# Routed experts: both input norms from one pass of statistics, biases one unit ahead, groups of batches 2,3,3 / 3,4,1 / 3,4,1

**Profile.** One profiled execution on the slowest core, in us unless ns is written; L12 is line 12 of the kernel. 1 busy time (PEld: TensorE's weight loads), 2 busy tenths in 40 slices (PEclk: granted clock), 3 DMA queues, 4 the chain that ended last, 5 costly groups with the idle time before them and its releaser, 6 DMA issues. The chain is left out here.

```text
span 5376.0 us, 170938 instructions
## 1 busy us (share of the span) xinstructions
PE 4021.1 (75%) x68260; PEld 3209.2 (60%) x68260; DVE 3002.9 (56%) x8193; ACT 1756.5 (33%) x3981; POOL 2678.7 (50%) x3024
## 2 busy tenths in 40 slices
PE   4779863573068888988888899888896579288493
PEld 2534443563047777777777777777774379277493
DVE  5822276654556565555556555655565644388723
ACT  4722231452023333333333333333332135111062
POOL 2310016514446665666666666666664241477643
PEclk8889986896579999999999999999997789699796
DMA  0030002563000000000000000000000146000152
GB/s 21 2 132 0 3 18 82 167 189 111 20 14 13 10 13 10 13 10 13 10 13 10 13 10 13 10 13 10 10 13 8 54 169 229 27 1 1 59 190 86
DMA packets 126212, 240.32 MB, mean 45 GB/s; under 512 B 24288, under 2 KB 60272, under 8 KB 123888
## 3 DMA queue, kind: packets, MB, share of 16 engines
q1 hardware_dynamic: 95344, 171.55, 10.0%
q0 software_dynamic: 16384, 33.59, 2.1%
q10 hardware_dynamic: 13824, 25.17, 1.4%
HBM read 171.51 MB, written 58.72 MB: 43 GB/s over the span
## 5 line engine op out<-in xcount | busy, mean ns | idle before, releaser
L2595 POOL TENSOR_TENSOR e_kd<-e_kd,e_tail 128x512 f32<-128x512 f32 x325 | 369.4, 1137 | 574.4 <-PE psum L2702 561.5
L2732 PE MATMUL psum<-e_T,e_N 64*64 64x32 f32 x10400 | 405.1, 231 | 68.5 <-remote 64.5
L2732 PEld LDWEIGHTS psum<-e_T,e_N 64*64 64x64 f32 x10400 | 368.8, 147 | 120.3 <-issue 113.1
L2702 PE MATMUL psum<-e_kd,e_k 64*64 64x64 f32 x10400 | 415.8, 235 | 1.4 <-issue 1.1
L2702 PEld LDWEIGHTS psum<-e_kd,e_k 64*64 64x64 f32 x10400 | 368.3, 147 | 6.4 <-issue 0.5
L693 POOL DMA_INDIRECT rows_in<-xn,m_idx x256 | 261.3, 1021 | 187.4 <-DVE m_idx L1088 114.6
L703 POOL DMA_INDIRECT m_back<-m_rows_out,m_idx x256 | 250.2, 977 | 188.7 <-issue 115.5
L2753 PE MATMUL psum<-e_Z,e_TT 64*64 64x32 f32 x8320 | 299.6, 222 | 29.1 <-DVE e_Z L3105 22.3
L3105 DVE COPY e_Z<-psum 64x256 f32<-64x256 f32 x325 | 135.8, 418 | 307.2 <-PE psum L2732 306.2
L826 PE MATMUL psum<-m_rowsT,m_w 128*128 128x128 f32 x2176 | 292.9, 292 | 16.4 <-issue 10.6
L2753 PEld LDWEIGHTS psum<-e_Z,e_TT 64*64 64x64 f32 x8320 | 271.0, 136 | 51.6 <-issue 37.9
(11 more groups left out here) (466 smaller groups left out, 10726.4 us busy)
## 6 DMA issues: line engine op xcount, KB each, us to landing
m_w<-in_m_w SPq DMA_DIRECT2D x80, 516.0 KB, 5.7
m_w<-in_m_w SPq DMA_DIRECT2D x224, 129.0 KB, 2.6
m_rows<-rows_in SPq DMA_DIRECT2D x96, 256.0 KB, 4.1
m_rows_out<-m_out ACTq DMA_DIRECT2D x96, 256.0 KB, 2.3
e_w<-in_e_w SPq DMA_DIRECT2D x66, 321.0 KB, 2.9
m_w<-in_m_w SPq DMA_DIRECT2D x80, 259.0 KB, 3.8
rows_in<-xn SPq DMA_DIRECT2D x6, 2048.0 KB, 23.4
m_wd<-in_m_wd SPq DMA_DIRECT2D x3, 2048.0 KB, 8.4
```

Of the source, the lines that this page charges most:

```text
L2595: return g.tensor_tensor(both_odd(dst[:], m), both_odd(src[:], m), gate.unsqueeze(1).broadcast_to((P, 2, nb, m)), ALU.mult)
L2702: r = pe.matmul(c.psum[half(h), G_, chunk(u)], keys[half(h), chunk(u)], both_odd(gated[half(h), :, chunk(u)], 1 << l), start=True, stop=True)
L2732: r = pe.matmul(c.psum[half(1 - h), Z_, u * HC:(u + 1) * HC], N[half(h), l - 1, chunk(u)], even(T[half(h), chunk(u)], 1 << l), start=True, ...
```

**Old kernel.**

- time, median of 3: 5373.74 us (5370.87 to 5387.39)
- the profiled execution's own time: 5377.83 us, span 5376.0 us
- busy PE, DVE, ACT, POOL: 4021.1 (75%), 3002.9 (56%), 1756.5 (33%), 2678.7 us (50%)
- mean granted TensorE clock: 0.868 of full speed
- bytes moved: 240.32 MB, mean 45 GB/s

**Computes.**

```python
# first (32 experts, 4 taken), "m1"
t = rmsnorm(x) * scale ; combine = softmax weights of the top 4 logits, 0 elsewhere
h1 = einsum('th,efh->tef', t, w1) + b1 ; h = min(glu, 7) * sigmoid(1.702 glu) * (clip(lin) + 1)
out = x + einsum('tef,ehf->th', h * combine, w2) + combine @ b2
# second (8 experts, 2 taken, F = 512), "m2"
xn = rmsnorm(x, eps = finfo.eps) * ln_w
out = sum_e w_e * ((silu(xn @ W1a_e + b1a_e) * (xn @ W1b_e + b1b_e)) @ W2_e + b2_e)
# third (8 experts, 2 taken, F = 512), "m3"
xhat = (x - mean(x)) * rsqrt(var(x) + 1e-6) ; normed = xhat * gamma_e + beta_e
out = sum_e w_e * (relu(normed @ W1_e + b1_e) @ W2_e + b2_e + x)
```

**Modification.**

- Class Twice replaces the two chained norms. It takes mean and variance of x once, and has GpSimd compute two factors of them, that of the outer norm and that of both norms in one. y2 is then x scaled by the second factor; acc (the outer norm's value) is made from x as well, in m3 beside y2, in m1 only where the base is added, and in m2 not at all. All powers of all batches stand ahead of the first scatter on GpSimd, where they stood between the scatters.
- In m1 the bias terms (L1112) of unit u + 1 are made where those of unit u were; the first ones stand before the loop.
- m2 and m3 have groups of 3, 4, 1 batches instead of 3, 5, which makes 8, 10, 4 k's instead of 8, 12. In m1 the ring of rows goes from 6 to 4 and that of weights from 4 to 5.
- A new tuple, phase, says in which group's loop a group's batches are gathered, summed and finished; phase G means behind the loop. GpSimd's order of gathers and post-norm powers follows it.

```diff
@@ -522,9 +522,9 @@
 class Plan:
 
 
-    def __init__(self, E, topk, blk, relu, batches, ring, wring):
+    def __init__(self, E, topk, blk, relu, batches, phase, ring, wring):
         self.E, self.topk, self.blk, self.batches, self.ring, self.wring = E, topk, blk, batches, ring, wring
-        self.G = len(batches)
+        self.G, self.phase = len(batches), phase
         self.b0 = [sum(batches[:g]) for g in range(self.G + 1)]
         self.FC, self.BPS = UNITS // E, L // blk
         self.sb = [-(-((n * L * topk + E * (blk - 1)) // blk) // self.BPS) for n in batches]
@@ -539,9 +539,45 @@
         return max(g for g in range(self.G) if k >= self.k0[g])
 
 
-PLANS = {"m1": Plan(32, 4, 128, False, (2, 3, 3), 6, 4), "m2": Plan(8, 2, 128, False, (3, 5), 3, 3), "m3": Plan(8, 2, 128, True, (3, 5), 3, 4)}
+PLANS = {"m1": Plan(32, 4, 128, False, (2, 3, 3), (2, 3, 3), 4, 5), "m2": Plan(8, 2, 128, False, (3, 4, 1), (1, 2, 3), 3, 3),
+         "m3": Plan(8, 2, 128, True, (3, 4, 1), (1, 2, 3), 3, 4)}
 MOST = max(p.G for p in PLANS.values())
 ROWS = [max(p.sb[g] * L for p in PLANS.values() if g < p.G) for g in range(MOST)]
+
+
+class Twice:
+
+
+
+    def __init__(self, st, s, eps):
+        self.c, self.eps = st.c, eps
+        self.stats, self.mv = st.sb("twice_stats", [P, NT, 6]), st.sb("twice_mv", [P, NT, 2])
+        self.var, self.rstd = st.sb("twice_var", [P, NT, 2]), st.sb("twice_rstd", [P, NT, 2])
+        self.var_ready, self.rstd_ready = s("var_ready"), s("rstd_ready")
+
+    def dve_stats(self, v, ch, b):
+        for t in range(TB):
+            r = v.bn_stats(self.stats[:, b * TB + t, :], self.c.x[:, b * TB + t, :])
+        ch.link(r)
+        for t in range(TB):
+            r = v.bn_aggr(self.mv[:, b * TB + t, :], self.stats[:, b * TB + t, :])
+        r.then_inc(self.var_ready, 1)
+
+    def pool_rstd(self, g, ch, b):
+
+        at = slice(b * TB, (b + 1) * TB)
+        g.wait_ge(self.var_ready, b + 1)
+        g.tensor_scalar(self.var[:, at, 0], self.mv[:, at, 1], LN_EPS, None, ALU.add)
+        ch.link(g.tensor_scalar(self.var[:, at, 1], self.mv[:, at, 1], 1.0 + self.eps, LN_EPS * self.eps, ALU.mult, ALU.add))
+        g.tensor_tensor(self.rstd[:, at, :], self.var[:, at, :], self.c.mhalf[:, 0:2 * TB].rearrange("p (t a) -> p t a", a=2),
+                        ALU.pow).then_inc(self.rstd_ready, 1)
+
+    def dve_apply(self, v, b, to, which):
+        v.wait_ge(self.rstd_ready, b + 1)
+        for t in range(b * TB, (b + 1) * TB):
+            r = v.tensor_scalar(to[:, t, :], self.c.x[:, t, :], self.mv[:, t, 0:1], self.rstd[:, t, which:which + 1],
+                                ALU.subtract, ALU.mult)
+        return r
 
 
 def stage_routed(core, tag, inner, eps, residual, kind):
@@ -562,8 +598,7 @@
     thr, iblk = st.load("thr", [P, pl.most * BPS]), st.load("iblk", [P, max(blocks)])
     gamma = None if relu else st.load("gamma", [P, 1])
     wd = st.load("wd", [P, E, FC * D], 1)
-    n1 = [Norm(st, f"pre{i}", LN_EPS) for i in range(2)]
-    n2 = [Norm(st, f"inner{i}", eps, rms=(inner == "rms")) for i in range(2)]
+    norm = Twice(st, s, eps)
     post = Post(st)
     ones = st.sb("ones", [P, P])
     first_of = {t: st.sb(f"first_of{t}", [P, E, t]) for t in set(tiles)}
@@ -612,16 +647,28 @@
         return g, b - pl.b0[g]
 
     def last_logits(g):
-        return max(5 + 2 * (pl.batches[g + 2] - 1), 3 * pl.batches[g])
+        return max(3 + 2 * (pl.batches[g + 2] - 1), 3 * pl.batches[g])
 
     def at(g, tick):
 
         end = last_logits(g) + 7 if g + 2 < G else 3 * pl.batches[g]
         return pl.u0[g] + min(tick, tick * (pl.sb[g] * FC * 2 // 3) // end)
 
-    def at_collect(j):
-        n = pl.sb[G - 1] * FC
-        return pl.u0[G - 1] + n // 2 + j * ((n // 2 - 2) // pl.batches[0])
+    def at_collect(b):
+
+        g, j = where(b)
+        p = pl.phase[g]
+        if p == G:
+            return NU
+        n = pl.sb[p] * FC
+        if g and p == g + 1:
+            return pl.u0[p] + 5 * (j + 1) + 2
+        if p == g + 1:
+            return pl.u0[p] + n // 2 + j * ((n // 2 - 2) // pl.batches[g])
+        return pl.u0[p] + n // 4 + 4 * j
+
+    def in_loop(b):
+        return at_collect(b) + 1 < NU
 
     def sum_due(b):
 
@@ -669,33 +716,12 @@
             ch = Chain(g, core.lasting_sem("pool_chain"))
             ch.reset()
 
-            def powers(i):
-
-                b0, b1 = pl.b0[i], pl.b0[i + 1]
-                n1[b0 % 2].pool_rstd(g, ch)
-                yield
-                for b in range(b0, b1):
-                    if i < 2 and b + 1 < b1:
-                        n1[(b + 1) % 2].pool_rstd(g, ch)
-                        yield
-                    n2[b % 2].pool_rstd(g, ch)
-                    yield
-                    if i >= 2 and b + 1 < b1:
-                        n1[(b + 1) % 2].pool_rstd(g, ch)
-                        yield
-
-            def scatter(i, step):
-
+            def scatter(i):
                 g.wait_ge(idx_ready, i + 1)
-                beside = powers(i + 1) if i + 1 < G else iter(())
                 for n in range(tiles[i]):
                     for k in range(K):
                         g.indirect_dma_start(out=xs[i], out_offset=bass.IndirectOffsetOnAxis(ap=idx[i][:, n, k:k + 1], axis=0),
                                              in_=y2[:, pl.b0[i] * TB + n, :], in_offset=None).then_inc(scattered[i], 16)
-                        if (n * K + k) % step == step - 1:
-                            next(beside, None)
-                for _ in beside:
-                    pass
 
             def gather(i, j, tile):
                 n = j * TB + tile
@@ -713,34 +739,22 @@
                 if earlier:
                     g.wait_ge(summed, earlier[-1] + 1)
 
-            for _ in powers(0):
-                pass
+            for b in range(B):
+                norm.pool_rstd(g, ch, b)
             for i in range(G):
-                scatter(i, 2 if i == 0 else 6)
-                if i >= 2:
-                    for j in range(pl.batches[i - 2]):
-                        may_gather(i - 2, j)
-                        for tile in range(TB):
-                            gather(i - 2, j, tile)
-            waiting = list(range(pl.b0[1]))
-            if G >= 3:
-                for b in waiting:
+                scatter(i)
+            late = list(range(B))
+            for i in range(G):
+                while late and in_loop(late[0]) and pl.phase[where(late[0])[0]] <= i:
+                    late.pop(0)
                     post.pool(g, ch)
-                waiting = []
-            for j in range(pl.batches[G - 2]):
-                may_gather(G - 2, j)
-                for tile in range(TB):
-                    gather(G - 2, j, tile)
-            for b in waiting:
-                post.pool(g, ch)
-            late = list(range(pl.b0[1], B))
-            for j in range(pl.batches[G - 1]):
-                may_gather(G - 1, j)
-                for tile in range(TB):
-                    gather(G - 1, j, tile)
-                    if tile == 1 and late[0] < pl.b0[G - 1] + j:
-                        late.pop(0)
-                        post.pool(g, ch)
+                for j in range(pl.batches[i]):
+                    may_gather(i, j)
+                    for tile in range(TB):
+                        gather(i, j, tile)
+                        if tile == 2 and late[0] <= pl.b0[i] + j - (2 if glu7 else 1):
+                            late.pop(0)
+                            post.pool(g, ch)
             for b in late:
                 post.pool(g, ch)
 
@@ -875,9 +889,9 @@
                 if g + 2 < G:
                     for j in range(pl.batches[g + 2]):
                         b = pl.b0[g + 2] + j
-                        if u == at(g, 4 + 2 * j):
+                        if u == at(g, 2 + 2 * j):
                             turn(b)
-                        if u == at(g, 5 + 2 * j):
+                        if u == at(g, 3 + 2 * j):
                             logits(b)
                     if u == at(g, last_logits(g) + 3):
                         ranks(g + 2)
@@ -1006,21 +1020,13 @@
             ch = Chain(v, core.lasting_sem("dve_chain"))
             ch.reset()
 
-            def rows_of(b):
-                return lambda t: c.x[:, b * TB + t, :]
-
             def acc_of(b):
                 return lambda t: acc[:, b * TB + t, :]
 
-            def first(b):
-                n1[b % 2].dve_stats(v, ch, rows_of(b))
-
-            def second(b):
-                ch.link(n1[b % 2].dve_apply(v, acc_of(b), rows_of(b)))
-                n2[b % 2].dve_stats(v, ch, acc_of(b))
-
-            def third(b):
-                n2[b % 2].dve_apply(v, lambda t: y2[:, b * TB + t, :], acc_of(b)).then_inc(y_ready, 1)
+            def normed(b):
+                if relu:
+                    norm.dve_apply(v, b, acc, 0)
+                norm.dve_apply(v, b, y2, 1).then_inc(y_ready, 1)
 
             def route(g):
                 T = tiles[g]
@@ -1103,6 +1109,8 @@
```

(59 more changed lines are left out.)

**Forecast.** It took serial heads and tails, and in the first loop a VectorE-ScalarE ring, as limits. Terms of -105, -48 and -39 us sum to -192; a little off for gathers holding up VectorE gives 5190 us, range 5140 to 5250.

**After the run.** The edit saved 2.4% of the run time.

| | before | changed |
|---|---|---|
| time, median | 5374.98 us (5370.87 to 5387.39) | 5248.45 us (5240.04 to 5255.62) |
| ratio | | 0.976, 95% interval 0.9736 to 0.9785 |
| span of the profiled execution | 5376.0 us | 5253.4 us |
| bytes moved | 240.32 MB | 248.79 MB |

A forecast was written before the change was run, and what follows sets the result against it.

The forecast's parts named there:

- the 70 us of the first loop: First mixture's loop: biases a unit ahead open the VectorE-ScalarE ring, 5.75 to 4.5 us a unit, 56 x 1.25 = 70 us less.
- shorter norms: First mixture's loop: group 2's shorter norms inside it save some 10 us.
- The forecast's way to a slower kernel: All three loops: VectorE waits, powers queued behind gathers; first loop stays at 5.75 us a unit; near 5400 us, slower 0.02.
- finishing group 0 behind gathers: First mixture's loop: finishing group 0's two batches waits behind gathers, costing about 20 us.
- heads 25, 30 and 23 us shorter: Ahead of the three loops: 25 us less in the first; powers first start the others some 30 and 23 us earlier.
- tails 20, 45 and 31 us shorter: Behind the loops: first 20 us shorter, second about 45; for the third's 71 us tail, 40 us expected with gathers beside group 2's loop.
- two more k's, with 5 us of routing in the second: Second and third loops: two more k's each, at 11 and 7.58 us, cost +22 and +15 us, plus 5 us routing in the second.

**Why the gain came, and why it was a third smaller than forecast.**

The words used here: in the first mixture of experts a unit takes one k, four blocks of 128 rows of one expert each. TensorE turns (transposes) its rows and runs the up and the down product, ScalarE and VectorE do the activation, VectorE copies the result out. The second and third mixtures have four units for each k. GpSimd scatters rows to DRAM in the order of their experts, gathers the results back, and computes powers, the reciprocal square roots of the norms. A ring is a set of buffers that loads fill in turn. What stands ahead of the loop over units is its head, what stands behind it its tail. The batches go through in groups.

**The main cause of the gain.** The kernel went from 5374.98 to 5248.45 us because the serial ends of the three mixtures of experts got shorter: what stands ahead of their loops by 23, 29 and 22 us, and what stands behind them by 26, 40 and 38 us, 178 us in all, by the timelines of the two kernels. Against it the loops of the second and the third grew by 28 and 29 us. The loop of the first, 56 units long, stayed at 390.8 and 390.7 us. Of the shorter ends, the place of the powers (38 us) and the third group (74 us of tail, for 56 us of loop) were shown by taking them back alone; the rest is read from the timelines.

**How near the forecast was.** The forecast sum was 192 us less, 105 of them in the first mixture, 48 in the second and 39 in the third; measured were 49, 41 and 32 us less. The time fell 1.6 us inside the range (5140 to 5250 us) although the largest term of the sum, the 70 us of the first loop, did not come, and tails 9 us better than forecast helped. That the range held was luck in this respect.

**Step: the biases a unit ahead bring the first mixture's unit from 5.75 to 4.5 us, 70 us in all. This step failed.** The forecast saw VectorE and ScalarE wait for each other in a closed loop (its ring), the sigmoid for biases that stood behind the previous unit's work. This ring was real: in the kernel before, ScalarE waited 73.5 us of a stretch of 155 us for the biases, and in the changed one these waits are gone. But the same change cut the ring of row buffers from 6 to 4, and this stood in the diff and had no term in the sum. SyncE issues in program order, and its queue waited 58.6 of 155 us for down products ahead of weight loads: the load of rows for k + 4 stands behind the load of weights for k + 4, and that one waits for the down product of k - 1. TensorE wants the rows right behind the down product of k. One unit is then all that is left for the issue of four weight loads (1.88 us) and the landing of rows (3.8 us median). TensorE turned every second k's rows only after a wait of up to 4.4 us, 37 us in a stretch of 155, and the unit, taken over 18 of them in the middle of the loop, went from 5.89 to 6.67 us. The late rows cost more than the wait: behind it TensorE's granted clock was 0.50 (1.2 GHz) and an up product took 3.62 us, where it took 1.95 us at 1.00. With nothing altered but the row loads issued two turns earlier in SyncE's order, same buffers and bytes, the unit took 4.55 us and the kernel 5187.27 us, 61 us less than the changed one. The missing term is the load's lead: 62 us of the loop (390.7 to 328.8 us). With it, the price of the opened ring was well sized: 5.89 to 4.55 us a unit in that stretch, and 62 us for the whole loop against the forecast's 60 (70 for the ring, 10 for shorter norms, less 20 for waits behind gathers).

**The forecast's way to a slower kernel came in part.** It had VectorE wait behind gathers in all three loops, and the first loop stay at 5.75 us a unit because rows and weights come no faster, near 5400 us in all. The rows did come too late, and VectorE did wait in the first and the third loop. But heads and tails were 178 us shorter all the same, and the kernel took 5248.45 us.

**The rings of before would not have kept the gain either.** With 6 row buffers and 4 weight buffers in the changed kernel the time was 5247.35 us, the same: VectorE waited 52.1 of 155 us for weights, since a bias made a unit ahead asks for its buffer a unit ahead. The earlier biases alone, in the kernel before, gave 5357.25 us, ratio 0.9984 (0.9968 to 1.0), with the same wait of 50.1 us in 140. The move of the biases needs the fifth weight buffer, and the smaller row ring needs the earlier row loads: only with both did the unit fall under 5 us. Six row buffers with five weight buffers were not run.

**Where the loop's units went.** From the first copy out to the 21st, before and changed: 174.9 and 147.6 us (the shorter norms of group 2 are in here, not taken apart from the rest); from there to the 39th 106.1 and 120.1 us (the late rows); from there to the 56th 109.8 and 122.9 us (mainly the waits of the next step).

**Step: finishing group 0 behind gathers costs about 20 us in the first loop. Right in kind, 12 us in size.** The changed kernel's VectorE waits 10.67 us and, for the second batch, 12.29 us for a power on GpSimd (the reciprocal square root of the post norm) that stands behind twelve gathers. The first of the two:

```profile
1168.84 0.68 DVE L1157 COPY m_out<-psum 128x512 f32<-128x512 f32 x1
...
1181.93 1.17 DVE L157 TENSOR_SCALAR m_post_z<-xT,m_post_mv,m_post_rstd 128x128 f32<-128x128 f32 x4 [10.67 <-POOL m_post_rstd L146]
...
1186.47 0.68 DVE L1157 COPY m_out<-psum 128x512 f32<-128x512 f32 x1
```

This makes 17.6 us between two copies out, twice; in the kernel before it was 11.7 us, twice.

**Step: heads 25, 30 and 23 us shorter. Right: 22.9, 28.6 and 21.8 us.** With the powers of the pre norms put back between GpSimd's scatters the heads grew by 13.8, 11.2 and 12.8 us and the kernel took 5277.51 us. That is the place of the powers; the other half fits the shorter norm work (one pass over x instead of two, and fewer writes), but was not isolated.

**Step: tails 20, 45 and 31 us shorter. Near: 26, 40 and 38 us.** In the first mixture, by the timelines, the order of GpSimd's work did it: the first batch finished in the tail waited 37.61 us for a power behind gathers before, and 1.69 us in the changed kernel, whose later batches wait some 10 us more in all. The third group's own part was measured: with groups of 3 and 5 the tails of the second and third mixtures were 69.2 and 69.3 us, against 31.1 and 33.0.

**Step: two more k's, with 5 us of routing in the second, cost 27 us in the second and 15 us in the third loop. Right for the second (28 us), wrong for the third (29 us).** Beside two k's of 7.6 us, the copy out in the third now stands behind sums that wait for gathers and for powers behind gathers:

```profile
5131.15 0.69 DVE L1157 COPY m_out<-psum 128x512 f32<-128x512 f32 x1 [0.29 <-DVE x L302]
5133.30 2.32 DVE L1167 SCALAR_TENSOR_TENSOR xT<-m_back,m_weights,xT 128x128 f32<-128x128 f32 x8 [1.45 <-DMA m_back<-m_rows_out,m_idx]
...
5140.75 1.15 DVE L157 TENSOR_SCALAR m_post_z<-xT,m_post_mv,m_post_rstd 128x128 f32<-128x128 f32 x4 [3.70 <-POOL m_post_rstd L146]
...
5142.66 0.69 DVE L1157 COPY m_out<-psum 128x512 f32<-128x512 f32 x1
```

11.5 us instead of 7.6 lie between these copies, and TensorE, whose next down product needs the copied bank, waits 3.66 us for the second. This is 3.9 of the 13 us beyond the two k's; a later interval of 10.74 us has a wait of 6.39 us for gathered rows ahead of its copy. The rest was not taken apart.

**Were the DMA engines the limit?** In the stretch that waited for rows the DMA engines were busy 63% and moved 184 GB/s, and SyncE was issuing for 55 of 155 us; with the row loads issued earlier the DMA engines took 86% and 259 GB/s. The Trainium skill (Perfetto Trace Analysis, section What "DMA-bound" means) lists what a DMA-bound kernel can be bound on: specific DMA engines, an issuing sequencer whose track is solid with DMAs, or, unlikely, SBUF reads. SyncE's queue was not solid, and the same engines moved the same bytes faster with nothing changed but the order of loads: the kernel waited for a load that was issued late.

Issue time is a part of that. Four weight loads took 1.88 us of SyncE, beside some 3.8 us to landing for the rows behind them. The Trainium skill (DMA: Bandwidth & Descriptors, section Issuing engines are not separate DMA queues) says that issuing from several engines saves only the sequencer's time to initiate a DMA, usually small beside the DMA itself. For one weight load that agrees here (0.33 us beside 2.3 us to landing); four in a row are half of the landing time of the rows behind them. What an issue from another engine would bring in this loop no run here shows.

**What to carry to other kernels.**

In this kernel a load's lead was not the number of its buffers but the distance, in program order of the issuing engine, from the last wait in front of it to its consumer: the same four row buffers gave 6.67 or 4.55 us a unit by the order of the loads alone. Before a ring is made smaller, or a consumer moved a unit ahead, count that distance in units of the new, shorter period and compare it with issue time plus landing time. When a diff opens one ring of waits, look for what it closed in the same lines, and give each resized buffer a term in the sum. Splitting work into more groups can hide a serial tail, but the added k's and the waits for GpSimd's in-order work take much of it back: here 28 us of loop in each mixture for 38 and 36 us of tail.

**What the runs showed of the hardware.**

TensorE's granted clock fell over the waits for rows. In the changed kernel it was 1.00 (2.4 GHz) from 1075.5 to 1079.0 us, TensorE then stood idle for 3.78 us, and from 1083.8 to 1088.3 us it was 0.50 (1.2 GHz). The mean was 0.80 in the stretch where every second row load came late, 0.93 in a like stretch of the kernel before with the same busy time (107.05 and 107.14 us of 155), and 0.97 once the loads came in time. TensorE's longest listed wait in these stretches was 2.4 us in the kernel before, 4.4 us in the changed one.

A GpSimd power of 128x4 elements takes 1.04 us and one of 128x8 1.67 us, so two norms' factors in one instruction cost less than in two.
